# Modulation rows of an adaLN block: grouped loads, and TensorE, VectorE, ScalarE and GpSimd work of the prologue in another order

## The diff under test

The rows sa and ca come in one transfer with one semaphore. ga and gb are loaded into the same buffer once both have been used, and sb and cb come together behind them. On TensorE, `ln_turn(0)` now stands right behind sa and ca, the rows ga and sb no longer stand ahead of the first projection, and ga, gb, sb, cb are spread over the work behind the first scores; the weight bounds of head 1 come last. VectorE takes the statistics of block 0 before the first row and normalises block 0 between the first two rows; what it does with sb and cb moves behind the second stage's q and k, and the low parts of the first probabilities behind that. ScalarE alternates the modulated chunks of block 0 with the weights' high parts, and rounds the first probabilities after all modulated blocks. GpSimd takes the low parts of block 1 ahead of the weights of head 1.

```diff
--- before.py
+++ after.py
@@ -173,9 +173,6 @@
         wmod_a = pre.place("wmod_a", [P, DC, 2 * D], F32)
         wmod_b = pre.place("wmod_b", [P, DC, 2 * D], F32)
         assert pre.at <= pT_at, pre.at
-        first_group = TB * 512 * 2
-        wmod_cb = SbufMap(nc, halves_at + first_group).place("wmod_cb", [P, DC, D], F32)
-        wmod_gb = SbufMap(nc, halves_at + QB * first_group + first_group).place("wmod_gb", [P, DC, D], F32)
         x_sb = SbufMap(nc, pT_at).place("x_sb", [P, NT, D], F32)
 
 
@@ -294,7 +291,7 @@
 
 
         c_landed = sem("c_landed")
-        mod_landed = [sem(f"mod_landed_{n}") for n in ("sa", "ca", "ga_sb", "cb", "gb")]
+        mod_landed = [sem(f"mod_landed_{n}") for n in ("sa_ca", "ga", "gb", "sb_cb")]
         x_landed = [sem(f"x_landed{b}") for b in range(QB)]
         rows_landed, ob_landed = sem("rows_landed"), sem("ob_landed")
         raw_landed = [sem(f"raw_landed_{n}") for n in "qkv"]
@@ -477,17 +474,18 @@
 
             for n, bias in enumerate((Q_b, K_b, V_b)):
                 sp.dma_start(bias_rows[H * n:H * n + H, :], bias).then_inc(rows_landed, 16)
-            for n in range(2):
-                sp.dma_start(wmod_a[:, :, n * D:n * D + D], wm[:, :, n * D:n * D + D]).then_inc(mod_landed[n], 16)
+            sp.dma_start(wmod_a[:], wm[:, :, 0:2 * D]).then_inc(mod_landed[0], 16)
             load_x(0)
             for n in range(3):
                 sp.dma_start(raw[n][:], w_dram[n][0]).then_inc(raw_landed[n], 16)
             load_x(1)
-            sp.dma_start(wmod_b[:], wm[:, :, 2 * D:4 * D]).then_inc(mod_landed[2], 16)
             load_x(2)
             load_x(3)
             sp.wait_ge(mod_mm, 3)
-            sp.dma_start(wmod_cb[:], wm[:, :, 4 * D:5 * D]).then_inc(mod_landed[3], 16)
+            for n, part in ((1, 2), (2, 5)):
+                sp.dma_start(wmod_a[:, :, (n - 1) * D:n * D], wm[:, :, part * D:part * D + D]
+                             ).then_inc(mod_landed[n], 16)
+            sp.dma_start(wmod_b[:], wm[:, :, 3 * D:5 * D]).then_inc(mod_landed[3], 16)
             sp.wait_ge(abs_ready, 1)
 
             def load_weights(h):
@@ -547,8 +545,6 @@
                     turn_values(*nxt, nxt[0])
 
             load_weights(0)
-            sp.wait_ge(mod_mm, 5)
-            sp.dma_start(wmod_gb[:], wm[:, :, 5 * D:6 * D]).then_inc(mod_landed[4], 16)
             stage(0, 0, None, (0, 1))
             with sp.Fori(0, H - 2) as h:
                 load_weights(h + 1)
@@ -813,6 +809,9 @@
                 by_feature(n).then_inc(w_featured, 1)
             ln_lo(0)
             ln_scales(0, 1)
+            ln_lo(1, (0, 1))
+            ln_scales(0, 2)
+            ln_lo(1, (2, 3))
 
             pool.wait_ge(w_split, 3)
             for n in range(3):
@@ -823,9 +822,6 @@
             pool.wait_ge(bias_ready, 2)
             pool.wait_ge(w_bounds, 1)
             sizes_of_bias(w_sum).then_inc(w_summed, 1)
-            ln_lo(1, (0, 1))
-            ln_scales(0, 2)
-            ln_lo(1, (2, 3))
             ln_scales(0, 3)
             ln_lo(2)
             ln_lo(3)
@@ -931,7 +927,7 @@
                 nc.scalar.activation(w_hi_t[n][:], w_f[n][:], ACT.Copy, scale=fac[:, n:n + 1]).then_inc(w_step, 1)
 
             def take_gate(n):
-                act.wait_ge(mod_mm, (4, 6)[n])
+                act.wait_ge(mod_mm, 4 + n)
                 nc.scalar.activation((ga_bc, gb_bc)[n][:], (pv, gen[2])[n][:], ACT.Copy).then_inc(mod_out, 1)
 
             def weight_sizes(h):
@@ -1021,14 +1017,10 @@
             act.sem_inc(at_ready, 1)
             act.sem_inc(at_stored, 16)
             act.wait_ge(mod_out, 2)
-            ln_modulate(0, 0)
-            ln_modulate(0, 1)
-            ln_modulate(0, 2)
-            first_hi(0)
-            ln_modulate(0, 3)
-            first_hi(1)
-            first_hi(2)
-            take_gate(0)
+            for ch in range(DC):
+                ln_modulate(0, ch)
+                if ch < 3:
+                    first_hi(ch)
             gen_hi_of("q", 0, 0)
             ln_modulate(1, 0)
             ln_modulate(1, 1)
@@ -1036,19 +1028,20 @@
             ln_modulate(1, 2)
             ln_modulate(1, 3)
             gen_hi_of("v", 0, 0)
-            act.wait_ge(w_bounds, 1)
-            weight_sizes(1)
             for t in range(TB):
                 exp_row(0, 0, t)
-            gen_hi_of("q", 1, 0)
-            for t in range(TB):
-                probs_hi(0, 0, None, t)
+            take_gate(0)
             take_gate(1)
             for ch in range(DC):
                 ln_modulate(2, ch)
+            gen_hi_of("q", 1, 0)
             gen_hi_of("k", 1, 0)
+            act.wait_ge(w_bounds, 1)
+            weight_sizes(1)
             for ch in range(DC):
                 ln_modulate(3, ch)
+            for t in range(TB):
+                probs_hi(0, 0, None, t)
             take_at_scale(0)
             gen_hi_of("v", 1, 0)
             with act.Fori(0, H - 2) as h:
@@ -1235,6 +1228,9 @@
                                              ident[:].unsqueeze(1).to_broadcast([P, DC, P]), ALU.mult))
                 link(nc.vector.tensor_reduce(modT[:, first:first + DC], tmp, AX_X, ALU.add))
 
+            def scale_of(first, dst):
+                link(nc.vector.tensor_scalar(dst[:], modT[:, first:first + DC], 1.0, None, ALU.add))
+                dve.sem_inc(mod_out, 1)
 
             def gen_out_of(kind, j, h):
                 src = bank_of(kind, j)
@@ -1370,9 +1366,11 @@
             dve.wait_ge(mod_mm, 1)
             link(nc.vector.tensor_copy(biasT[:], pv[:, 0:3 * H]))
             nc.vector.scalar_tensor_tensor(sizesT[:], biasT[:], -1.0, biasT[:], ALU.mult, ALU.max).then_inc(mod_out, 1)
+            ln_stat_of(0)
+
             dve.wait_ge(mod_mm, 2)
             columns(0, gen[0])
-            ln_stat_of(0)
+            normalise_x(0)
             dve.wait_ge(mod_mm, 3)
             columns(DC, gen[1])
             link(nc.vector.tensor_scalar(scale_a[:], modT[:, DC:2 * DC], 1.0, None, ALU.add))
@@ -1387,7 +1385,6 @@
             dve.sem_inc(mod_out, 1)
             dve.sem_inc(gen_out, GENS)
             dve.sem_inc(at_scaled, 2)
-            normalise_x(0)
             take_bounds(0, gen[2][:, 0:3 * P].rearrange("p (n d) -> p n d", n=3))
             factors(0)
             take_columns(0)
@@ -1402,13 +1399,9 @@
             first_lo(1)
             normalise_x(1)
             first_lo(2)
-            dve.wait_ge(mod_mm, 5)
-            columns(3 * DC, gen[1])
-            dve.sem_inc(c_step, 1)
             ln_stat_of(2)
             gen_out_of("q", 0, 0)
             gen_out_of("k", 0, 0)
-            ln_stat_of(3)
             gen_out_of("v", 0, 0)
 
             dve.wait_ge(exps_clear, TB - 1)
@@ -1420,20 +1413,23 @@
             score_row(0, 0, 2)
             row_inverse(0, 0, 1)
             score_row(0, 0, 3)
+            normalise_x(2)
             row_inverse(0, 0, 2)
             row_inverse(0, 0, 3)
-            normalise_x(2)
-            take_bounds(1, pv[:, 0:3 * P].rearrange("p (n d) -> p n d", n=3))
+            ln_stat_of(3)
             gen_out_of("q", 1, 0)
             normalise_x(3)
+            gen_out_of("k", 1, 0)
+            dve.wait_ge(mod_mm, 6)
+            columns(3 * DC, pv)
+            dve.sem_inc(mod_out, 1)
+            dve.wait_ge(mod_mm, 7)
+            columns(4 * DC, gen[0])
+            scale_of(4 * DC, scale_b)
+            take_bounds(1, pv[:, 0:3 * P].rearrange("p (n d) -> p n d", n=3))
             for t in range(TB):
                 probs_lo(0, 0, t)
-            gen_out_of("k", 1, 0)
             factors(1)
-            dve.wait_ge(mod_mm, 7)
-            columns(4 * DC, pv)
-            link(nc.vector.tensor_scalar(scale_b[:], modT[:, 4 * DC:5 * DC], 1.0, None, ALU.add))
-            dve.sem_inc(c_step, 1)
             with dve.Fori(0, H - 2) as h:
                 for hh, j, prev, nxt in stages(h, False):
                     stage(hh, j, nxt)
@@ -1845,8 +1841,8 @@
             pe.wait_ge(c_step, 1)
             pe.wait_ge(mod_landed[0], 16)
             mod_rows(gen[0], wmod_a[:, :, 0:D])
-            pe.wait_ge(mod_landed[1], 16)
             mod_rows(gen[1], wmod_a[:, :, D:2 * D])
+            ln_turn(0)
             pe.wait_ge(h_bounded, 1)
             pe.wait_ge(abs_ready, 1)
             for ch in range(DC):
@@ -1855,39 +1851,38 @@
             pe.wait_ge(w_summed, 1)
             nc.tensor.matmul(gen[2][:, 0:3 * P], ones_w[:], w_sum[:].rearrange("p n d -> p (n d)"), start=False,
                              stop=True).then_inc(w_bounds, 1)
-            ln_turn(0)
-            pe.wait_ge(mod_landed[2], 16)
-            pe.wait_ge(mod_out, 1)
-            mod_rows(pv, wmod_b[:, :, 0:D])
-            mod_rows(gen[1], wmod_b[:, :, D:2 * D])
             project("q", 0, 0)
             ln_turn(1)
-            pe.wait_ge(c_step, 2)
             project("k", 0, 0)
             pe.wait_ge(bound_out, 1)
             project("v", 0, 0)
             pe.wait_ge(ln_mod, 2 * DC)
```

(31 more changed lines are left out.)

## The program it belongs to

```python
mod = (silu(c) @ wmod).reshape(1, 6, 1, 512)          # c: 1x512, wmod: 512x3072
sa, ca, ga, sb, cb, gb = (mod[:, n] for n in range(6))
ga, gb = gate(ga), gate(gb)                            # sign(g) * max(|g|, 0.25)
h = layernorm(x) * (1 + ca) + sa                       # x: 1x2048x512
x = x + ga * attention(h)                              # 16 heads of 128, causal, Q K V O weights and biases
h = layernorm(x) * (1 + cb) + sb
x = x + gb * ffn(h)                                    # 64 routed experts (top 4) and 2 shared ones
```

## The kernel as it stood

| what | value |
| --- | --- |
| time, median of 3 (lowest, highest) | 2002.18 us (2000.1, 2003.66) |
| the profiled execution's own time | 2003.66 us |
| its span in the profile | 2001.8 us |
| PE busy | 1931.2 us (96%) |
| DVE busy | 1423.1 us (71%) |
| ACT busy | 1122.3 us (56%) |
| POOL busy | 578.6 us (29%) |
| PE busy in 0 to 20, 20 to 40, 40 to 60, 60 to 80 us | 10.16, 16.59, 18.48, 19.61 us |
| DMA share in the same stretches | 0.86, 0.75, 0.18, 0.43 |

### One profiled run, no edit

The page is one execution under the profiler, slowest core; times in us unless marked ns, Lnnn a source line. Parts: engine busy times, 40 slices in busy tenths (PEclk is TensorE's granted clock), DMA queues, the critical chain, the costliest instruction groups (busy, mean ns, idle before and its releaser), DMA issues.

```text
span 2001.8 us, 33856 instructions
## 1 busy us (share of the span) xinstructions
PE 1931.2 (96%) x9825; PEld 1145.6 (57%) x9825; DVE 1423.1 (71%) x3588; ACT 1122.3 (56%) x1643; POOL 578.6 (29%) x583
## 2 busy tenths in 40 slices
PE   7999999999999999999999999899999999999998
PEld 3444444444444444444444444578877778777786
DVE  6879778788787787797797797845546833333477
ACT  4867667676676776776676675613343144354411
POOL 5533032132131230330330312640000122222265
PEclk8999999999999999999999999999999999999999
DMA  6477777777777777777777778964421199999675
GB/s 242 117 173 172 175 172 173 187 169 173 176 172 176 173 173 175 173 172 177 173 172 175 172 155 190 229 189 133 137 92 32 32 305 290 296 294 315 216 211 189
DMA packets 932711, 366.16 MB, mean 183 GB/s; under 512 B 754817, under 2 KB 885937, under 8 KB 932657
## 3 DMA queue, kind: packets, MB, share of 16 engines
q1 hardware_dynamic: 922416, 331.93, 64.7%
q0 software_dynamic: 10240, 33.56, 5.3%
HBM read 138.86 MB, written 41.94 MB: 90 GB/s over the span
## 4 chain that ended last, share of the span: by engine, by line
PE 68%; DVE 9%; issue 6%; DMA 6%; POOL 4%; SPq 4%; ACT 3%; DVEq 0%; ACTq 0%; POOLq 0%
PE gen L1742 9%; PE gen L1744 9%; PE gen L1743 9%; PE strip L1742 6%; PE strip L1744 5%; PE strip L1743 5%; PE pv L1744 5%; PE pv L1742 5%; PE pv L1743 5%; PE strip L2062 4%; SPq L503 3%; DVE p_lo L1318 3%; DMA wd_sb<-in_L_ffn_Wd 3%; POOL gath L907 2%; PE strip L2069 2%
## 5 line engine op out<-in xcount | busy, mean ns | idle before, releaser
L963 ACT ACTIVATE exps<-exps,nbias,cols_now 128x128 f32<-128x128 f32 (+15 forms) x256 | 329.8, 1289 | 165.2 <-DVE cmin L1304 163.3
L1318 DVE SCALAR_TENSOR_TENSOR p_lo<-exps,rinv,p_hi 128x512 f16<-128x512 f32 (+3 forms) x256 | 407.0, 1615 | 13.9 <-ACT p_hi L972 13.3
L972 ACT ACTIVATE p_hi<-exps,rinv 128x512 f16<-128x512 f32 (+3 forms) x256 | 333.9, 1351 | 27.1 <-issue 12.6
L1294 DVE TENSOR_SCALAR_CACHE_REDUCE exps<-strip 128x512 f32<-128x512 f32 x384 | 250.9, 687 | 128.5 <-PE strip L1744 125.9
L1742 PE MATMUL strip<-kT_hi,qT_hi 128*128 128x512 f16 (+3 forms) x640 | 220.1, 349 | 23.0 <-DVE kT_lo L1247 16.1
L1743 PE MATMUL strip<-kT_lo,qT_hi 128*128 128x512 f16 (+3 forms) x640 | 222.8, 348 | 0.0
L1742 PE MATMUL pv<-pT,v 128*128 128x512 f16 (+3 forms) x640 | 222.1, 347 | 0.0
L1743 PE MATMUL pv<-pT,v 128*128 128x512 f16 (+3 forms) x640 | 222.1, 347 | 0.0
L1744 PE MATMUL strip<-kT_hi,qT_lo 128*128 128x512 f16 (+3 forms) x640 | 220.6, 348 | 0.0
L1744 PE MATMUL pv<-pT,v 128*128 128x512 f16 (+3 forms) x640 | 218.8, 347 | 0.0
L766 POOL TENSOR_TENSOR wq_f<-wq_f,fac 128x512 f32<-128x512 f32 x15 | 15.6, 1040 | 700.6 <-PE gen L1744 700.6
(11 more groups left out here) (288 smaller groups left out, 4351.1 us busy)
## 6 DMA issues: line engine op xcount, KB each, us to landing
at_dram<-at_f SPq DMA_DIRECT2D x64, 256.0 KB, 2.5
wg_sb<-in_L_ffn_Wg SPq DMA_DIRECT2D x64, 256.0 KB, 4.6
wu_sb<-in_L_ffn_Wu SPq DMA_DIRECT2D x64, 256.0 KB, 5.1
wd_sb<-in_L_ffn_Wd SPq DMA_DIRECT2D x64, 256.0 KB, 6.0
yb_dram<-yb SPq DMA_DIRECT2D x64, 256.0 KB, 5.9
a_f<-at_dram SPq DMA_DIRECT2D x58, 256.0 KB, 2.7
pT<-p_hi SPq DMA_TRANSPOSE x320, 2.7
pT<-p_lo SPq DMA_TRANSPOSE x320, 2.8
```

The lines of the kernel that those rows point to most:

```text
L963: nc.scalar.activation(row, row, ACT.Exp, bias=nbias[:, t:t + 1], scale=cols_now[:, LOGIT_UP:LOGIT_UP + 1], accum_out=rsum[:, t:t + 1]).th ...
L972: nc.scalar.activation(p_hi16[:, 0:j + 1, t, :], row, ACT.Copy, scale=rinv[:, t:t + 1]).then_inc(p_hi, 1)
L1294: nc.vector.tensor_scalar(exps[:, t, 512 * ch:512 * ch + w], strip[u % STRIPS][:, 0:w], 1.0, None, ALU.mult, ALU.max, accum_out=cmax[:, t, ...
L1318: nc.vector.scalar_tensor_tensor(p_lo16[:, 0:j + 1, t, :], row, rinv[:, t:t + 1], p_hi16[:, 0:j + 1, t, :], ALU.mult, ALU.subtract).then_i ...
```

## A guess before measuring

TensorE has hardly a hole once the loop runs, so delay of the loop's start and of VectorE's work owed there passes on nearly whole: 7 + 2 + 3 - 1.5 = about +10.5 us, giving 2012.5 us, range 2006 to 2018.

## On the chip

The kernel now needs 0.78% more time.

The changed kernel takes 2018.42 us (median of 6 runs, 2014.28 to 2022.05), the kernel before 2002.92 us in the same comparison (6 runs, 2000.1 to 2007.52). The ratio is 1.0078, 95% interval 1.0066 to 1.0090: slower by about 15.5 us.

What follows compares the result with a forecast made beforehand.

Steps and rivals of the forecast that it cites:

- The front: Start of the prologue: h_rows 2 us later, modulation of block 0 2 us earlier; no term in the sum.
- The hole ahead of the first projection: Without ga and sb TensorE idles some 8 us, starts at most 2 us earlier; a lower clock may take that back.
- 7 us for the rows ga and sb: Behind the first scores, where TensorE is full, the 7.2 us of moved rows add 7 us.
- 2 us for modulation of block 3, cb's columns and the bounds: End of the prologue: these come last, one behind the other, about 2 us later start of the loop.
- 3 us for the late probabilities: First probabilities rounded last, low parts ahead of the loop's first score row; strip buffers fill, TensorE waits about 3 us.
- 1 or 2 us of slack: At the stage boundary at 84.9 us, which hangs on VectorE, slack takes 1 or 2 us off; 1.5 in the sum.

## Looking back

### Why the prediction was right in direction and wrong in size

The prediction was 2012.5 us (2006 to 2018), by a loss of 10.5 us; measured were 2018.4 us against 2002.9 us, a loss of 15.5 us. Beside the times, a mark in each profiled execution is used: the start of the ScalarE operation that takes the scale of head 1, at 146.5 us in the kernel before and 161.3 us in the changed one. Each mark is of one execution and sure to about 2 us. Step by step:

- **The front.** Expected: the row h_rows 2 us later, the modulation of block 0 2 us earlier, with no term in the sum for either. Measured: 1.7 us later and 2.1 us earlier. These two came as expected, but the front isn't free by the mark: with the front of the change alone in the kernel before (sa and ca in one transfer, block 0 normalised and turned earlier, ScalarE's and GpSimd's work for blocks 0 and 1 in the new order), the first scores came 1.0 us earlier and the mark of head 1 1.8 us later. By its time, 2006.1 us against 2004.8, a ratio of 1.0010 (0.9997 to 1.0024), it can't be told from no loss.
- **The hole ahead of the first projection.** Expected: without the rows ga and sb TensorE idles some 8 us, starts the projection at most 2 us earlier and loses that at the lower clock. Measured: it idled 9.9 us, started 2.1 us earlier (34.7 against 36.8 us; the prediction read 36.9), and the projection took 5.3 us at the lower of the two clock levels (granted clock 0.50) against 2.6 us. The first scores came 0.7 us later, in a time that differed by 1.8 us between kernels with the same front. This step was right.
- **7 us for the rows ga and sb, which then stand behind the first scores, "where TensorE is full".** TensorE computed 6.9 us more there. What that costs hangs on the rest. With the end of the prologue in its old order the rows cost 6.1 us at head 1 (154.4 us, against 148.3 us with the front alone), near the 7 us. With the new order they cost next to nothing: with those two rows alone put back ahead of the first projection the kernel still took 2019.5 us (ratio 1.0065, 1.0043 to 1.0088), and from the first scores to the mark 112.7 us against 112.6. The prediction took the two as terms of a sum; they overlap.
- **2 us for modulation of block 3, cb's columns and the bounds, which come last, 3 us for the late probabilities, less 1 or 2 us of slack: 3.5 us in all.** This is the step that failed. With the end of the prologue alone put back in its old order, all four rows still behind the first scores, the kernel took 2014.2 us (ratio 1.0046, 1.0030 to 1.0062, against 1.0078, 1.0066 to 1.0090), and the mark came 6.9 us earlier, 5.1 us of them behind the first scores. With the rows ga and sb at their old place the same new order costs 11.3 us (159.6 against 148.3 us). And there was no slack: VectorE's first score row of the loop came 14.4 us later, the next stage 14.9 us, head 1 14.8 us and head 15 14.3 us later.

Added one behind the other in this order, the four terms are thus 1.8 us for the front (expected 0), 6.1 us for the rows (7), 6.9 us for the new order (5) and no slack (-1.5): 14.8 us at head 1 where 10.5 were summed. Each term is within 2 us of its forecast, but three of the four missed to the same side. In the other order, the new order of the end before the rows, the terms are 1.8, 11.3 and 1.6 us.

**The main cause** of the slower kernel is the new order of the end of the prologue. Undone alone it gives back 5.1 to 6.9 us at head 1, while the moved rows undone alone give back 0 to 1.6 us; added alone to the kernel with the new front it costs 11.3 us, the rows 6.1 us. In the changed kernel the trace shows where it acts. Between the first scores and the end of cb's row TensorE idles 0.5 us in 28.1, so what stands on VectorE behind that row counts: 7.7 us to its first score row of the loop, with the low parts of the first probabilities (3.1 us), the bounds and the factors of head 1, where it was 3.3 us before. TensorE waits 2.5 us at the loop's start and 2.7 us for that first score row. Moving only the bounds and factors ahead of cb's columns brought the first score row 2.5 us and head 1 2.1 us earlier, of which 1.1 us stood already at the first scores; the share of the low parts is read from the trace and wasn't tried alone.

With the rows ga and sb ahead of the first projection again, another part of the new order takes over, which was not in the prediction at all. ScalarE takes the high part of q of block 1 behind the four modulated chunks of block 2 (5.3 us). VectorE works in order, so q's low part holds the normalisation of block 3, that the turning of block 3 on TensorE, which then waits 3.6 us, and behind the wait the turning and cb's row run at a lower clock (granted 0.63 from 65.2 to 73.0 us). Moving this one instruction ahead of the modulation gave 2010.8 us (ratio 1.0036, 1.0022 to 1.0049) against 2019.5 us without the move (1.0065, 1.0043 to 1.0088), and head 1 6.2 us earlier. In the changed kernel the same late instruction (68.3 us, ready to be taken by 56.5) held TensorE by about 1 us only, by which the turning of block 3 took longer than that of block 2, as the rows filled the time; the move wasn't tried there. Of the other 5.1 us of the 11.3, 3.7 went when q, the weight sizes, the bounds and the factors of head 1 were all moved early. What is left, about 1.5 us, are the late probabilities and the rest of the new order together.

Apart, the new order and the rows cost 11.3 and 6.1 us, together 13.0 us: while the chain over q is there, the rows hide under it, and while the rows are there, most of the chain's waiting is filled.

Three things stay open. The front alone comes 1.8 us late at head 1 though its first scores are 1.0 us early: between the first scores and the loop TensorE is idle 1.9 us against 0.4 before, and which edit makes that was not tried. How much of the 6.9 us in the changed kernel belongs to the probabilities, and how much to the place of cb's row, was not taken apart. And with q, bounds and factors all early and the probabilities late, head 1 came 3.7 us earlier than with q alone early, but the medians are equal (2010.9 and 2010.8 us); the executions of the two spread over 6.8 and 4.3 us, more than or about as much as what is asked of them.

### What to carry to other kernels

Where engines work in order, a moved instruction delays everything behind it, not only what reads it. Before summing what comes last, follow each engine's new list, and for every instruction that waits name what stands behind it and who waits for that: here, with the two rows back at their old place, one 0.7 us operation behind the modulation of a block held a second engine's unrelated normalisation, and through it the third engine. An engine that looks full can hide a chain of equal length; take the work away and the wait shows up in its place, so causes have to be undone together as well as apart. And a mark in one execution carries that execution's own spread: compare it first at a point up to which the programs are the same.

### What was not expected of the hardware

A wait of TensorE does not by its length alone tell whether the clock falls. With the rows ga and sb back at their old place, a wait of 3.06 us between them and the first projection was followed by matmuls 0.22 us apart, at the full level (granted clock 1.00 from 34.7 to 39 us). A wait of 2.87 us at the loop's start, with the high part of q taken early besides, was followed by matmuls at 1.2 GHz (0.50 from 70.9 to 74 us), and in the changed kernel the wait of 2.5 us at the loop's start let the clock fall only about 1.3 us after the matmuls had begun again.
